# A two-layer block with routed weights: block loads and VectorE transposes for the tokens of groups 4 to 7

**Profiler page.** How to read it: one execution, slowest core, us unless ns; L and a number is a source line. 1 busy time by engine, 2 the same in 40 slices (tenths; PEclk the granted TensorE clock), 3 DMA queues, 4 the chain that set the end, 5 groups by cost and what they waited for, 6 DMA issues and landing times.

```text
span 103.9 us, 3202 instructions
## 1 busy us (share of the span) xinstructions
PE 95.4 (92%) x770; PEld 88.7 (85%) x770; DVE 68.2 (66%) x273; ACT 66.2 (64%) x194; POOL 65.1 (63%) x135
## 2 busy tenths in 40 slices
PE   4889968999999999999999999999999999999920
PEld 4668738999689989998999899997999999999910
DVE  2058279929564947595559825692858987739891
ACT  1544858864946859675885678675866675866600
POOL 4009864589599596849692987369705985724260
PEclk9999999999999999999999999999999999999999
DMA  2999999899999687793355332561465533030311
GB/s 71 278 307 298 257 379 350 329 399 429 372 336 277 162 291 223 249 324 110 99 159 154 106 84 55 173 164 38 116 190 132 180 105 102 5 101 0 101 50 51
DMA packets 18163, 19.75 MB, mean 190 GB/s; under 512 B 1634, under 2 KB 12898, under 8 KB 18018
## 3 DMA queue, kind: packets, MB, share of 16 engines
q1 hardware_dynamic: 17856, 19.29, 59.8%
q10 hardware_dynamic: 290, 0.27, 1.0%
HBM read 17.45 MB, written 2.10 MB: 188 GB/s over the span
## 4 chain that ended last, share of the span: by engine, by line
PE 78%; DVE 6%; ACT 5%; DMA 4%; issue 3%; SPq 1%; POOLq 1%; ACTq 1%; POOL 0%; DVEq 0%
PE p_hid L440 27%; PE p_out L458 24%; PE p_last L411 7%; PE p_lo L380 4%; PE p_hi L391 4%; DMA tok<-in_x_dram 4%; PE p_t L429 3%; PE p_lo L401 2%; PE p_t L365 2%; PE p_lo L402 2%; ACT hidT L599 1%; DVE stats L687 1%; SPq L217 1%; PE p_out L380 1%; ACT h_fin L582 1%
## 5 line engine op out<-in xcount | busy, mean ns | idle before, releaser
L599 ACT ACTIVATE hidT<-p_hid,b_hid 128x128 f32<-128x128 f32 x128 | 36.7, 372 | 15.8 <-PE p_hid L440 15.4
L440 PE MATMUL p_hid<-x1T,w_hid 128*128 128x128 f32 x256 | 34.0, 276 | 0.6 <-ACT x1T L588 0.3
L440 PEld LDWEIGHTS p_hid<-x1T,w_hid 128*128 128x128 f32 x256 | 31.4, 192 | 3.0 <-issue 2.9
L458 PE MATMUL p_out<-wo_sb,hidT 128*128 x216 | 28.5, 275 | 0.0
L458 PEld LDWEIGHTS p_out<-wo_sb,hidT 128*128 128x128 f32 x216 | 26.3, 192 | 0.0
L275 POOL TENSOR_TENSOR tok<-tok,b_last 128x128 f32<-128x128 f32 x32 | 13.5, 455 | 5.8 <-DMA b_last<-in_rows_dram 5.8
L301 POOL TENSOR_TENSOR tok<-tok,bo_row 128x128 f32<-128x128 f32 x32 | 13.9, 464 | 1.8 <-DVE bo_row L778 1.8
L727 DVE TENSOR_TENSOR tok<-p_out,tok 128x256 f32<-128x256 f32 x15 | 6.3, 422 | 12.4 <-PE p_out L458 11.8
L310 POOL TENSOR_TENSOR rstd<-var,minus_half 128x2 f32<-128x2 f32 x15 | 10.7, 712 | 2.2
L720 DVE TENSOR_SCALAR n_tok<-tok,mv,rstd 128x128 f32<-128x128 f32 x28 | 9.0, 384 | 3.7 <-POOL rstd L282 3.7
L582 ACT ACTIVATE h_fin<-p_lo,b_fin 128x128 f32<-128x128 f32 x28 | 8.1, 367 | 5.1 <-PE p_hid L440 2.5
(11 more groups left out here) (87 smaller groups left out, 121.7 us busy)
## 6 DMA issues: line engine op xcount, KB each, us to landing
w_hid<-in_wi_dram SPq DMA_DIRECT2D x32, 256.0 KB, 3.4
wo_sb<-in_wo_dram SPq DMA_DIRECT2D x1, 2048.0 KB, 11.9
tok<-in_x_dram SPq DMA_DIRECT2D x7, 256.0 KB, 4.8
out_dram<-tok SPq DMA_DIRECT2D x7, 256.0 KB, 3.5
w_first<-in_w_dram SPq DMA_DIRECT2D x20, 64.0 KB, 4.1
wo_early<-in_wo_dram SPq DMA_DIRECT2D x4, 256.0 KB, 6.9
bo_row<-in_rows_dram SPq DMA_DIRECT2D x1, 512.0 KB, 7.0
g_row<-in_rows_dram SPq DMA_DIRECT2D x1, 512.0 KB, 5.6
```

Of the source, the lines that this page charges most:

```text
L440: mm = nc.tensor.matmul(p_hid[i % 2][:, k, :], w_hid[:, i % SLOTS, k * P:(k + 1) * P], x1T[:, i, :], start=True, stop=True)
L458: mm = nc.tensor.matmul(out_at, hidT[:, i % 2, k, :], second, start=(k == 0), stop=(k == KI - 1))
L599: nc.scalar.activation(hidT[:, i % 2, k, :], p_hid[i % 2][:, k, :], ACT.Gelu, bias=b_hid[:, bass.ds(e, 1), k]).then_inc(hidT_ready, 1)
```

**Timings so far.**

| what | value |
|---|---|
| time, median of 3 runs (lowest to highest) | 107.76 us (105.67 to 107.9) |
| the profiled execution's own time, and its span | 106.12 us, 103.9 us |
| TensorE matmul busy | 95.4 us, 92% of the span |
| VectorE, ScalarE, GpSimd busy | 68.2, 66.2, 65.1 us |
| chain that ended last: TensorE, VectorE, ScalarE, DMA | 78%, 6%, 5%, 4% |
| SyncE's DMA queue | 17856 packets, 19.29 MB, 59.8% of 16 engines' span |
| w_hid load, 256 KB, median from issue to landing | 3.4 us |
| wo_sb load, 2048 KB, issued at 18.46 us, from issue to landing | 11.9 us |
| 128x512 VectorE add from PSUM (`add_branch`), mean | 0.687 us |

**Reference program.**

```python
# layer 0, c = branch of the sequence; gelu is the exact one
h   = gelu(x @ w1[c] + b1[c])
h   = gelu(h @ w2_sr + b2_sr)            # only for c == 2, where h has 256 columns
y   = x + h @ w_last[c] + b_last[c]
x1  = (y - mean(y)) * rsqrt(var(y) + 1e-5) * gamma + beta
# layer 1, e = expert of the sequence
h   = gelu(x1 @ Wi[e] + bi[e])           # 128 x 512 per sequence
r   = h @ Wo[e] + bo[e] + x1
out = (r - mean(r)) * rsqrt(var(r) + 1e-12) * g[e] + be[e]
```

**Change tried.** The tokens of groups 4 to 7 are loaded a second time, into `x_blocks`, as four transfers per group. Each brings 32 feature columns to 32 partitions, in runs of 32 floats (128 bytes), 512 runs a transfer and 2048 a group, so that a VectorE transpose of 32x32 blocks turns the tile into `xT`. These groups' TensorE transposes and their ScalarE copies go. `tok` is still loaded, behind the blocks and the branch weights of its group. `transpose_n(n - 1)` stands ahead of `mid_product(n)` in the loop, and `hidden(4)` ahead of `mid_product(3)` before it. The diff, cut:

```diff
+        x_blocks = sb("x_blocks", [P, 2, G, S])
...
-        at_xT = [p_t, p_hid[0], p_t, p_out[1]] + [p_t] * (NG - 4)
+        at_xT = [p_t, p_hid[0], p_t, p_out[1]]
...
+            def load_x_blocks(n):
+                if n >= 6:
+                    sp.wait_ge(xT_turned, n - 5)
+                for b in range(P // B):
+                    cols = slice(b * B, b * B + B)
+                    sp.dma_start(x_blocks[cols, n % 2].rearrange("t n (m h) -> t (n m) h", h=B),
+                                 x[n * G:(n + 1) * G, :, cols].rearrange("n (m t) h -> t (n m) h", t=B)
+                                 ).then_inc(x_blocks_loaded[n % 2], 16)
...
-            load_x(4)
             load_w_hid(4, 2)
             sp.dma_start(wo_sb[:], wo).then_inc(wo_loaded, 16)
+            load_x_blocks(4)
             load_w_hid(6, 2)
             load_w_first(4)
+            load_x(4)
+            load_x_blocks(5)
+            load_w_first(5)
             load_x(5)
-            load_w_first(5)
-            load_x(6)
-            load_x(7)
             for g in range(NG):
                 if g + 6 < NG:
+                    load_x_blocks(g + 6)
                     load_w_first(g + 6)
+                    load_x(g + 6)
                 if g + 2 < NG:
                     load_w_hid((g + 2) * G, G)
...
             def add_last_bias(n):
-                pool.wait_ge(xT_done, 2 * n + 2)
+                if n < 4:
+                    pool.wait_ge(xT_done, 2 * n + 2)
+                else:
+                    pool.wait_ge(x_loaded[n], 16)
...
             def first_product(n):
...
+                elif n >= 4:
+                    pe.wait_ge(xT_turned, n - 3)
...
             output(2, None)
+            hidden(4)
+            mid_product(3, c3)
+            output(3, None, after_mid=True)
+            last_product(3, br3)
             pe.wait_ge(x1T_copied, 4)
-            transpose_x(4)
-            mid_product(3, c3)
-            hidden(4, after_mid=True)
-            last_product(3, br3)
-            output(3, None)
-            pe.wait_ge(xT_copied, 6)
             transpose_n(2)
...
                 hidden(i + 2)
-                if n + 1 < NG:
+                output(i + 1, ex[1])
+                if n < NG:
                     pe.wait_ge(x1T_copied, 2 * n - 2)
-                    transpose_x(n + 1)
-                output(i + 1, ex[1])
-                if n < NG:
+                    transpose_n(n - 1)
                     mid_product(n, c)
...
                 hidden(i + 3, after_mid=n < NG)
-                if n < NG:
-                    if n + 1 < NG:
-                        pe.wait_ge(xT_copied, 2 * n)
-                    else:
-                        pe.wait_ge(x1T_copied, 2 * n - 2)
-                    transpose_n(n - 1)
                 output(i + 2, ex[2])
...
             copy_x1T(1)
-            copy_xT(4)
             _, ex = load_values(act, "act_ex", expert_of, G, G, E - 1)
+            gelu_hidden(4, ex[0])
             gelu_fin(3)
-            gelu_hidden(4, ex[0])
...
                 gelu_hidden(i + 2, ex[2])
-                if n + 1 < NG:
-                    copy_xT(n + 1)
-                if n < NG:
+                if n < NG:
+                    copy_x1T(n - 1)
                     gelu_fin(n)
...
                 gelu_hidden(i + 3, ex[3])
-                if n < NG:
-                    copy_x1T(n - 1)
...
+            def turn_blocks(n):
+                dve.wait_ge(x_blocks_loaded[n % 2], 16 * (P // B) * ((n - 4) // 2 + 1))
+                dve.wait_ge(hi_done, n - 1)
+                nc.vector.transpose(flat(xT[:, n % 2]), flat(x_blocks[:, n % 2])).then_inc(xT_turned, 1)
...
             for g in range(NG - 1):
                 n = g + LEAD
                 ex_next = load_experts(g + 1)
+                if n + 1 < NG:
+                    turn_blocks(n + 1)
                 if n < NG:
                     add_branch(n)
```

More of the change, by code:

```diff
@@ L11 @@
 I32 = mybir.dt.int32
+B = 32
 EPS0 = 1e-5
@@ L107, in conditional_then_expert_layers @@
         x_loaded = [None] + [sem(f"x_loaded{k}") for k in range(1, NG)]
+        x_blocks_loaded = [sem(f"x_blocks_loaded{k}") for k in range(2)]
+        xT_turned = sem("xT_turned")
         w_in_loaded = sem("w_in_loaded")
@@ L370, in first_product @@
                     pe.wait_ge(xT_copied_by_dve, n - 1)
-                elif n > 0:
-                    pe.wait_ge(xT_copied, 4 if n == 1 else 2 * n - 2)
+                elif n >= 4:
+                    pe.wait_ge(xT_turned, n - 3)
+                elif n == 1:
+                    pe.wait_ge(xT_copied, 4)
                 if n >= 3:
@@ L527, in _ @@
                 hidden(i + 2)
-                if n + 1 < NG:
-                    pe.wait_ge(x1T_copied, 2 * n - 2)
-                    transpose_x(n + 1)
                 output(i + 1, ex[1])
                 if n < NG:
+                    pe.wait_ge(x1T_copied, 2 * n - 2)
+                    transpose_n(n - 1)
                     mid_product(n, c)
```

**Outcome.** The edit cost 7.9% of the run time.

The kernel with the change takes 115.25 us (median of 4 runs, 114.16 to 118.61) against 106.77 us before in the same comparison: a ratio of 1.0795, 95% interval 1.0742 to 1.0848. It is 8% slower, some 8.5 us, and the time lies above the predicted range. The profiled execution took 114.16 us and has a span of 111.6 us. A ratio here is not always the quotient of the two medians, as the ratios leave out executions in a slower state that the kernel before shows too.

What follows compares the result with a forecast made beforehand. The prediction took TensorE as hardly idle from about 16 to 96 us. A 3.5 us load wait less 2.0 us of transposes gave +1.5 us, plus 0.2 us for the first turned tile: 109.5 us, range 105.4 to 113.0 us.

Steps and rivals of the forecast that it cites:

- TensorE hardly idles, so what leaves its stream shortens the run as long as its inputs come in time: From about 16 to 96 us, TensorE was taken as the limit; removing its work saves time if inputs arrive in time.
- The gain of 2.0 us from four sets of transposes: On TensorE's chain, removing four transpose sets, 0.66 us for the first and 0.44 us for a later one, saves 2.0 us.
- The price of the loads: Block loads on the DMA engines, 2.8 us a group, delay sequence 8's expert weights to about 45.2 us.
- The other side: If 128-byte packets cost little more than bytes, three blocks take 3 us, no wait, about 105.8 us; chance of faster 0.15.
- the 8.4 us of the sum: DMA time of three groups' blocks ahead of sequence 8's expert weights, at an estimated 2.8 us a group.
- A wait of 3.5 us, met once: At sequence 8's expert weights, landing at about 45.2 us while TensorE would want them at 41.7 us: 3.5 us once.
- Later groups have slack: Behind the wait for sequence 8's expert weights, loads of later groups were expected to add no further wait.

**Why the prediction was wrong.**

The change made the kernel 8% slower, 115.25 us against 106.77 us. The main cause: the 64 KB block transfers with 512 runs each kept SyncE, the one engine that issues the large loads, for 11.7 us ahead of the expert weights of sequence 8. These were issued at 45.9 us in place of 35.1 us, and the branch weights and tokens of group 4 were issued late as well. TensorE stood 6.8 us for these loads, 3.85 us of it at the weights of sequence 8, and then ran part of two products at 1.2 GHz, 1.7 us more. With 0.4 us in front of another product, and less the 2.0 us of the transposes, that makes 6.9 us; in the trace the last output product ended 7.2 us later (103.6 against 96.4 us). With the block transfers alone taken out, and the loads at their old places, the kernel took 0.9953 of the time before. With the same bytes and runs in one issue a group, in place of four, the ratio was 1.0436 in place of 1.0795. That the runs fill a queue behind the 2 MB load is the likely reason for the longest issues; the runs show the hold-up, not the queue itself.

Point by point:

- "TensorE hardly idles, so what leaves its stream shortens the run as long as its inputs come in time." Right, and the condition decided. Without the block transfers the kernel was no slower (0.9953).
- The gain of 2.0 us from four sets of transposes was too large: 0.5 us in the timed runs without block transfers, 1.2 us in their spans. The first set, 0.66 us, brought about 0.2 us at the next expert product, since TensorE then stood 0.36 us in front of that product, most likely for register loads which an output product had covered before the change moved it.
- The price of the loads is the step that failed. The prediction reckoned it as time of full DMA engines, 2.8 us a group, which moved the landing of sequence 8's weights from 38.8 to 45.2 us (its own terms, 35.1 and 3.4 us, give 38.5), and put SyncE's time to issue the transfers at nothing. In the trace the weights landed at 49.4 us, 11.0 us later than the 38.4 us before. The DMA engines were 0.58 to 0.69 busy from 30 to 45 us. There the trace has 4197 packets of 128 bytes, on average 12.8 ns each, so the 128 of a group on each of 16 engines take 1.6 us, less than the prediction put. Only group 4's packets fell into full engines, from 19 to 30 us, 17.4 ns each and 2.1 us of 16 engines. What was dear was the issue: 2.0 to 2.1 us a group at best, and 7.5 us for group 4, whose third and fourth transfers were held up behind the 2 MB load.
- The other side, "if 128-byte packets cost little more than their bytes ... no wait arises": three groups' packets took about 5.3 us (2.1 and twice 1.6 us), between the 3 us of that case and the 8.4 us of the sum. By the prediction's own working that leaves a wait of 0.4 us. The 3.85 us came from the issue, which neither side priced.
- "A wait of 3.5 us, met once." One wait of 3.85 us was found, but the agreement is chance: the weights landed at 49.4 us, not 45.2 us, and TensorE asked for them at 45.6 us, not 41.7 us, because it had been held up before. That wait is part of the loss; with these weights issued first in the loop, at 40.8 us, it was gone.
- Left out altogether: the slow clock behind that wait (1.7 us), and the stalls ahead of it that the late loads caused, 2.9 us. Of these, 0.9 us was a wait for the branch weights of group 4, and 2.0 us came by way of GpSimd, which stood 5.0 us at the tokens of group 4 in front of the deviation of group 3, a step of the norm that TensorE needed next. The prediction counted moved tokens only as time in the queue and did not follow those of group 4 to the engine that takes them in program order. With the expert weights moved first in SyncE's loop the ratio was 1.0436; with the tokens of group 4 loaded early as well, 1.0214. What then remained was one wait of 1.94 us for the branch weights of group 4, again behind the blocks.
- "Later groups have slack." Right: behind 53 us TensorE waited for no load.

The Trainium skill, "DMA: Bandwidth & Descriptors", section "Issuing engines are not separate DMA queues", says that issuing from several engines only saves the time to initiate a DMA, "which is usually small relative to the DMA itself". For one block transfer with room in the queue the trace agrees: 0.49 us to issue, 3.6 us (median) from issue to landing. For the whole row of them it differs: held-up ones took up to 3.7 us to issue, and from 30 to 45 us SyncE issued without a break while the DMA engines were 0.58 to 0.69 busy. With the issues moved to ScalarE the ratio was still 1.0678; SyncE's loads were in time again, and ScalarE stood instead. The same page, section "Rules for kernel authors", advises to coalesce many small transfers into one large one. The trace agrees: one issue of 2048 runs took 0.50 us where four issues of 512 runs took 2.09 us.

**What to carry to other kernels.**

Price an added transfer three times: its bytes and runs on the DMA engines, its time on the engine that issues it, and what stands behind it in that engine's order. Where a large load is still under way, many short runs can hold up the issuing engine, and every load behind them moves. For each load that a change moves, ask which engine takes it in program order and what that engine does next: here a bias that had slack stood in front of a deviation that had none.

**What the runs showed of the hardware.**

- An issue can take microseconds behind a large load. Behind one of 2 MB the first two 512-run transfers took 0.42 and 0.63 us to issue, the third and fourth 3.71 and 2.62 us. With 128 runs each, four took 2.11 us at the same place, and the hold-up came later. With all 2048 runs in one transfer it was issued in 0.70 us, and the next load took 9.7 us.
- A held-up issue stops the issuing engine's other work: when ScalarE issued the transfers, it stood 4.50 and 4.28 us ahead of its next activations.
- The number of runs hardly changes the length of an issue that is not held up: 0.33 to 0.43 us with 128 runs, 0.49 us with 512, 0.50 us with 2048.
- In the mixed stretch from 30 to 45 us of the kernel with the change a packet of 128 bytes took 12.8 ns of a DMA engine on average, one of 512 bytes 28.4 ns.
- After 3.85 us without work TensorE's granted clock was 0.75 from 50 to 55 us, and the first 16 matmuls took 3.5 us where they take 1.8 us. Waits of 1.22 and 0.83 us with the expert weights moved first, and one of 1.94 us with the tokens early as well, left it at 1.00.
